# Work for the first pair of rows moved from two linear attentions into the phases ahead of them

**Trace summary.** The page is one execution under the profiler, slowest core; times in us unless marked ns, Lnnn a source line. Parts: engine busy times, 40 slices in busy tenths (PEclk is TensorE's granted clock), DMA queues, the critical chain, the costliest instruction groups (busy, mean ns, idle before and its releaser), DMA issues. The chain is left out here.

```text
span 1503.2 us, 29184 instructions
## 1 busy us (share of the span) xinstructions
PE 1376.5 (92%) x10530; PEld 1008.3 (67%) x10530; DVE 923.1 (61%) x2219; ACT 588.0 (39%) x900; POOL 101.3 (7%) x95
## 2 busy tenths in 40 slices
PE   4899998999989999989999799999599999999598
PEld 1455455555567666658888788888388877777475
DVE  6866556676647787766649544343376683567743
ACT  1111111111169999965433422232054433344452
POOL 0000000000010000006330520000000003000000
PEclk9999999999999999999999899999799999999699
DMA  8977778878640000001013100000300302113101
GB/s 249 313 265 233 227 246 253 275 259 276 217 119 31 2 2 2 3 30 49 1 35 138 56 1 1 1 1 1 90 1 1 96 19 73 41 31 112 29 28 41
DMA packets 90370, 144.67 MB, mean 96 GB/s; under 512 B 21786, under 2 KB 26394, under 8 KB 90250
## 3 DMA queue, kind: packets, MB, share of 16 engines
q1 hardware_dynamic: 85094, 130.95, 26.9%
q10 hardware_dynamic: 5156, 12.08, 2.6%
HBM read 134.76 MB, written 8.24 MB: 95 GB/s over the span
## 5 line engine op out<-in xcount | busy, mean ns | idle before, releaser
L386 PE MATMUL banks<-raw,oh_d 128*64 128x512 f32 (+1 forms) x720 | 194.0, 614 | 31.4 <-DMA raw<-in_edge_attr_dram 31.3
L300 DVE TENSOR_SCALAR oh_s<-iota_s,src_f 128x1250 bf16<-128x1250 f16 x360 | 195.7, 544 | 0.6 <-issue 0.6
L298 DVE TENSOR_SCALAR oh_d<-iota_s,dst_f 128x64 f32<-128x64 f16 x360 | 90.4, 251 | 106.6 <-PE banks L386 75.1
L381 PEld LDWEIGHTS banks<-oh_s,oh_d 128*64 128x64 bf16 (+1 forms) x1080 | 67.0, 113 | 126.2 <-issue 111.1
L381 PE MATMUL banks<-oh_s,oh_d 128*64 128x418 bf16 (+1 forms) x1080 | 133.2, 352 | 12.4 <-DVE oh_s L300 12.4
L1071 DVE SCALAR_TENSOR_TENSOR er<-er,counts 125x500 f32<-125x500 f32 x160 | 101.1, 675 | 40.8 <-ACT er L1058 39.3
L1045 ACT ACTIVATE er<-banks,five 125x1000 f32<-125x1000 f32 x100 | 109.1, 1091 | 21.8 <-PE banks L991 19.5
L1058 ACT ACTIVATE er<-er,five 125x1000 f32<-125x1000 f32 x100 | 112.3, 1124 | 0.0
L1004 PE MATMUL banks<-er,vs 125*32 125x250 f32 x1600 | 104.5, 378 | 1.5 <-DVE er L1071 1.5
L386 PEld LDWEIGHTS banks<-raw,oh_d 128*64 128x64 f32 (+1 forms) x720 | 51.6, 138 | 57.0 <-issue 42.0
L587 PE MATMUL banks<-moe_v2h,moe_ht 128*125 128x512 f32 x240 | 79.5, 406 | 0.0
(11 more groups left out here) (500 smaller groups left out, 3341.4 us busy)
## 6 DMA issues: line engine op xcount, KB each, us to landing
raw<-in_edge_attr_dram SPq DMA_DIRECT2D x360, 256.0 KB, 5.8
gn_all<-in_f_w_dram SPq DMA_DIRECT2D x8, 512.0 KB, 7.3
edge_counts<-cst ACTq DMA_DIRECT2D x5, 610.4 KB
gn_cin<-edge_counts SPq DMA_DIRECT2D x10, 305.2 KB
rows_x<-in_x_dram ACTq DMA_DIRECT2D x10, 250.0 KB
edge_sums<-es ACTq DMA_DIRECT2D x10, 250.0 KB
gn_ein<-edge_sums SPq DMA_DIRECT2D x10, 250.0 KB
out_dram<-rows_z SPq DMA_DIRECT2D x10, 250.0 KB
```

The lines of the kernel that those rows point to most:

```text
L298: dve.tensor_scalar(oh_d[:, c, 0:hi - lo], iota_s[:, t * P + lo:t * P + hi], dst_f[:, ds(g, 1)], None, ALU.is_equal)
L300: dve.tensor_scalar(oh_s[:, c, 0:N], iota_s[:, 0:N], src_f[:, ds(g, 1)], None, ALU.is_equal).then_inc(s_oh[c], 8)
L381: pe.matmul(banks[lo:hi, 4 * s + b, 0:SW], oh_db[:, 2 * j + w, 0:hi - lo], oh_s[:, 2 * j + w, b * SW:(b + 1) * SW], start=start, stop=stop ...
L386: ins = pe.matmul(banks[lo:hi, 4 * s + 3, :], oh_d[:, 2 * j + w, 0:hi - lo], raw[:, NS * half + 2 * j + w, :], start=start, stop=stop, ski ...
```

**Timings so far.**

| | us |
|---|---|
| median of three runs | 1504.27 (1501.26 to 1504.55) |
| profiled execution, its own time | 1505.42 |
| span of its trace | 1503.2 |
| TensorE busy in the span | 1376.5 (92%) |
| TensorE busy from 668.00 to 676.05 (border to mix0) | 3.38, granted clock 0.58 |
| TensorE busy from 1065.00 to 1083.00 (border to mix1) | 2.19, granted clock 0.60 |
| TensorE busy from 676.00 to 700.00 | 24.00, granted clock 1.00 |

**Task.**

```python
# layer 0
xn = layernorm(x)
x = x + graph_attention(xn, edges) + mix0(xn)       # mix0: linear attention
x = x + experts(layernorm(x))                       # 8 experts, top 2, and a shared one
# layer 1
xn = layernorm(x)
x = x + graph_convolution(xn, edge_attr, edges) + mix1(xn)
x = x + pooled_experts(x)

def mix1(x):
    xn = layernorm(x) * ln_gamma + ln_beta          # mix0 has no such norm of its own
    q, k, v = split(xn @ qkv_w.T + qkv_b)           # 8 heads of 64
    q, k = elu(q) + 1, elu(k) + 1
    kv = einsum("bhnd,bhne->bhde", k, v)
    out = einsum("bhnd,bhde->bhne", q, kv) / (einsum("bhnd,bhd->bhn", q, k.sum(2)) + eps)
    return out @ out_w.T + out_b + x
```

**Patch.**

`MixKeys` now holds the `Normed` object of the following mix block, the buffers of its rows and the loads of gamma and beta. Rows, transposes, `high` and `low` of its first pair are called in the attention phase (for mix0, into PSUM banks 4 and 5) and in the experts phase (for mix1, into banks 0 and 1, with rows called between two hidden tiles of the last pair). The statistics of the last pair of rows are called at the start of mix1 (`last_stats`, `last_roots`); the ninth tile's part is called before the last output has ended. `later=True` marks semaphores that live on beyond the border. Three buffers of the experts are given to mix1's rows, and two buffers of mix0 share memory (`inv = sq`). Two classes without use are removed.

```diff
@@ -591,17 +538,19 @@
 class Normed:
-    def __init__(self, k, sb, name, x, mean, rstd, ident, bank, affine=None):
+    def __init__(self, k, sb, name, x, mean, rstd, ident, bank, affine=None, start=None, later=False):
         self.k, self.x, self.mean, self.rstd, self.ident, self.bank = k, x, mean, rstd, ident, bank
+        self.start = bank if start is None else start
         self.affine = affine
         self.xn = sb(f"{name}_xn", [P, 2, D], F32)
         self.hi = sb(f"{name}_hi", [128, KT, 2, P], F32R)
         self.lo = sb(f"{name}_lo", [128, KT, 2, P], F32R)
-        self.s_xn = k.sem(f"s_{name}_xn")
-        self.s_aff = k.sem(f"s_{name}_aff")
-        self.s_xt = k.sem(f"s_{name}_xt")
-        self.s_hi = k.sem(f"s_{name}_hi")
-        self.s_lo = k.sem(f"s_{name}_lo")
+        self.s_xn = k.sem(f"s_{name}_xn", later=later)
+        self.s_aff = k.sem(f"s_{name}_aff", later=later)
+        self.s_xt = k.sem(f"s_{name}_xt", later=later)
+        self.s_hi = k.sem(f"s_{name}_hi", later=later)
+        self.s_lo = k.sem(f"s_{name}_lo", later=later)
     def parts(self):
         return self.hi, self.lo
@@ -626,12 +575,12 @@
         for h in range(2):
             pe.wait_ge(self.s_xn, 2 * i + h + 1)
             for c in range(KT):
-                ins = pe.transpose(self.k.banks[:, self.bank + h, c * P:(c + 1) * P],
+                ins = pe.transpose(self.k.banks[:, (self.bank if i else self.start) + h, c * P:(c + 1) * P],
                                    self.xn[:, h, c * 128:(c + 1) * 128], self.ident[:P, :P])
             ins.then_inc(self.s_xt, 1)
-    def psum(self, h):
-        return self.k.banks[:, self.bank + h, 0:KT * P].rearrange("p (c n) -> p c n", n=P)
+    def psum(self, i, h):
+        return self.k.banks[:, (self.bank if i else self.start) + h, 0:KT * P].rearrange("p (c n) -> p c n", n=P)
     def high(self, act, i, used=None, value=0, step=0, halves=(0, 1)):
...
@@ -829,13 +729,55 @@
 class MixKeys:
-    def __init__(self, k, name, wqkv):
+    def __init__(self, k, name, wqkv, x, mean, rstd, ident, start=None, affine=None, stats=None, room=False, place=()):
         self.shelf = k.shelf(f"{name}_", high=True)
         self.source = wqkv.rearrange("(c p) f -> p c f", p=128)
         self.wk = self.shelf.weights("wk", [128, KT, D])
         self.wv = self.shelf.weights("wv", [128, KT, D])
         self.w = Split(k, f"{name}w", halves(self.source[:, :, D:2 * D], self.wk)
                        + halves(self.source[:, :, 2 * D:], self.wv), later=True)
+        rows = [self.shelf(nm, [P, D], F32) for nm in ("gamma", "beta")] if affine else None
+        self.room = []
+        def roomy(nm, shape, dt):
+            self.shelf(f"{nm}_room", [128, 1256], F32)
+            self.room.append(self.shelf.at)
+            return k.nc.alloc_sbuf_tensor_at(f"{name}_{nm}", shape, dt, offset=self.shelf.at)
+        place = iter(place)
+        def placed(nm, shape, dt):
+            self.shelf.spans.append(next(place))
+            return k.nc.alloc_sbuf_tensor_at(f"{name}_{nm}", shape, dt, offset=self.shelf.spans[-1][0])
+        self.xt = Normed(k, roomy if room else placed if stats else self.shelf, f"{name}k", x, mean, rstd, ident, 0, rows, start, later=True)
+        self.affine = list(zip(rows, affine)) if affine else []
+        self.s_aff = k.sem(f"s_{name}_aff", later=True)
+        self.stats = PairStats(k, self.shelf, "st2", x, *stats, later=True) if stats else None
+    def load(self, sp):
+        self.w.load(sp)
+        for out, source in self.affine:
+            sp.dma_start(out[:, :], source.partition_broadcast(P)).then_inc(self.s_aff, 16)
+    def rows(self, dve):
+        if self.affine:
+            dve.wait_ge(self.s_aff, 16 * len(self.affine))
+        self.xt.rows(dve, 0)
+    def last_roots(self, act):
+        if self.stats:
+            self.stats.root(act, NP - 1, 0)
+            self.stats.root(act, NP - 1, 1)
+    def last_stats(self, dve):
+        if self.stats:
+            self.stats.tile(dve, NT - 1)
+            self.stats.first(dve, NP - 1)
+            self.stats.second(dve, NP - 1)
+            self.stats.third(dve, NP - 1)
 class NodeSums:
@@ -921,11 +863,12 @@
         TOTAL = NP * NU
         AHEAD, RING = 3, 5
         HI = float(np.exp(np.float32(5.0)))
-        mixed = MixKeys(k, "mix0", mix_wqkv)
+        mixed = MixKeys(k, "mix0", mix_wqkv, x, mean, rstd, ident, 4, room=True)
         added = NodeSums(k, y[:P, :, :], ones_in)
         early.rest(sb)
         kh, kl, qh, ql = early.kh, early.kl, early.qh, early.ql
-        counts = [early.counts] + [sb(f"counts{i}", [P, NT, 2, P], U16) for i in range(1, NP - 1)] + [early.cst]
+        counts = [early.counts] + [nc.alloc_sbuf_tensor_at(f"counts{i + 1}", [P, NT, 2, P], U16, offset=at)
+                                   for i, at in enumerate(mixed.room)] + [early.cst]
         er = sb("er", [P, RING, 2, 4 * P], F32)
         so = sb("so", [128, 2, 4 * P], F32)
         zr = sb("zr", [P, 2, 2, 4], F32)
...
@@ -1034,6 +977,8 @@
                     values(m)
                     if m >= 7 and m % UNITS == 2:
                         back(m - 3)
+            pe.wait_ge(s_r, TOTAL - 1)
+            mixed.xt.transposes(pe, 0)
             back(TOTAL - 1)
         @block.scalar
@@ -1057,6 +1002,7 @@
                 act.wait_ge(s_r, n + 1)
                 act.activation(er[:, n % RING, :, :], er[:, n % RING, :, :], ACT.Exp,
                                bias=five[:, 1:2]).then_inc(s_e, 1)
+            mixed.xt.high(act, 0)
         @block.vector
         def _(dve):
@@ -1117,7 +1063,10 @@
                     out(n - 2)
                 if n >= 9 and n % UNITS == 4:
                     divide(n - 5)
+                if n == TOTAL - 9:
+                    mixed.rows(dve)
             out(TOTAL - 1)
+            mixed.xt.low(dve, 0)
             divide(TOTAL - 1)
             dve.wait_ge(s_on, HP * NP)
             for t in range(NT - 2, NT):
...
@@ -1357,7 +1301,7 @@
                         act.wait_ge(s_ba, max(t - 2, 1))
                     act.activation(sq[:, t % 2, :], y[:, t, :], ACT.Square).then_inc(s_bs, 1)
-            xt.high(act, 0)
+            early.last_roots(act)
             if bias:
                 act.wait_ge(s_row, landed)
             for i in range(NP):
@@ -1410,13 +1354,10 @@
         @block.vector
         def _(dve):
-            if affine:
-                dve.wait_ge(s_aff, 32)
-            xt.rows(dve, 0)
+            early.last_stats(dve)
             if base:
                 dve.tensor_scalar(ab[:, 0, :], base[1][:, :], 1.0, None, ALU.add)
                 dve.tensor_tensor(ab[:, 1, :], base[0][:, :], base[1][:, :], ALU.mult).then_inc(s_ab, 1)
-            xt.low(dve, 0)
             for i in range(NP):
                 if i + 1 < NP:
                     xt.rows(dve, i + 1)
...
@@ -1586,6 +1528,12 @@
         pool.memset(self.sel_raw[:, :, :], 0.0).then_inc(self.s_zero, 1)
         pool.memset(self.vb[2][:, :], 0.0).then_inc(self.s_zero, 1)
+    def give_rows(self):
+        for span in self.turned:
+            self.shelf.spans.remove(span)
+        return self.turned
     def selector(self, act):
         act.wait_ge(self.s_small, 48)
         act.copy(self.sel[:, :, :], self.sel_raw[:, :, :]).then_inc(self.s_sel, 1)
...
@@ -1640,7 +1588,9 @@
     EX, FT = 8, 12
     v1, vs1, v2, vg, vb, sel_r, b1, xt = (early.v1, early.vs1, early.v2, early.vg, early.vb, early.sel, early.b1, early.xt)
     w, late = early.w, early.late
-    mixed = MixKeys(k, "mix1", mix_wqkv)
+    mixed = MixKeys(k, "mix1", mix_wqkv, x, mean, again, ident, affine=affine, stats=(mean, rstd, again),
+                    place=early.give_rows())
+    stats = mixed.stats
     with k.shelf("moe_") as sb, ExitStack() as ctx:
         def sem(nm):
             return k.sem(f"s_moe_{nm}")
...
@@ -1737,6 +1686,8 @@
                     hidden(i, q)
                 if i + 1 < NP:
                     xt.transposes(pe, i + 1)
+                else:
+                    mixed.xt.transposes(pe, 0)
                 output(i, 0)
                 if i + 1 < NP:
                     gate(i + 1)
@@ -1781,8 +1732,7 @@
                 if i + 1 < NP:
                     xt.high(act, i + 1, s_h, FT * i + FT)
                     weights_exp(i + 1)
-            stats.root(act, NP - 1, 0)
-            stats.root(act, NP - 1, 1)
+            mixed.xt.high(act, 0, s_h, FT * NP)
         @block.vector
         def _(dve):
@@ -1864,20 +1814,25 @@
                         stats.second(dve, i - 1)
                     if i and q == 8:
                         stats.third(dve, i - 1)
+                    if i + 1 == NP and q == 10:
+                        mixed.rows(dve)
                 if i + 1 < NP:
                     xt.low(dve, i + 1)
+                else:
+                    mixed.xt.low(dve, 0)
                 finished(i, 0)
                 if i + 1 < NP:
                     choose(i + 1)
-                finished(i, 1)
```

(50 more changed lines are left out.)

**Forecast.** The prediction took borders between blocks, where TensorE stands still, as the bound. From 1504.3 us it subtracted 4.0 (mix1) and 0.5 (mix0) to reach 1499.8 us, 8 in 10 between 1494.0 and 1503.8.

**After the run.** About level: a run takes 0.34% less time than it did.

The changed kernel took 1500.63 us (median of 20 runs, 1494.40 to 1503.61), the kernel before 1504.05 us (median of 20 runs beside them, 1498.01 to 1511.59). The ratio is 0.9966, 95% interval 0.9951 to 0.9982: faster by 0.34%, about 5 us; the two medians alone differ by 3.4 us.

The account below looks back on a forecast made before the run.

Parts of the forecast that it names:

- All of it leaves the gap, but most is not kept.: Border before mix1: TensorE's 20 us standstill all leaves the gap, keys and values start some 17 us earlier; most is lost.
- The row loads, estimated 2.4 us earlier.: Mix1's other row loads, holding VectorE and ScalarE until 1087.90: 2.4 us earlier without the two broadcasts ahead of them.
- The rows between hidden tiles, estimated 3.2 us.: Inside the experts: TensorE waits for four operations on the last pair's rows (0.75 us each) before its transposes, 3.2 us.
- The lower clock ahead of the queries, estimated 1.5 us.: Mix1's queries: 1.5 us taken off the 5.6 us gain for a lower clock after TensorE's new idle time behind the values.
- Mix1 in all, estimated 4.0 us.: Second border: queries at 1091.6 instead of about 1097.2, 5.6 us, less 1.5 for the clock; about 4 us stay.
- Mix0, estimated 0.5 us.: First border: of 4 us for rows, transposes and rounding, node sums, low halves and low clock leave a 0.5 us gain.

**Why the prediction was right, and where its terms were not.**

The prediction was 1499.8 us in a range of 1494.0 to 1503.8, faster; 1500.63 us was measured. It expected the whole gap at mix1 to be emptied, most of that to be lost again at the queries, and some 4 us to stay. This mechanism held. That the sum came within 1 us is in part luck: in the trace mix1's stretch gained 6.1 us and not 4.0, and the stretch behind mix1 lost 2.3 us that the sum did not have.

**The main cause.** The loads of gamma and beta, two of five broadcasts, left mix1's block. Before, VectorE waited 10.07 us for beta; keys, values and queries followed one behind the other, and the queries started without a wait at 1097.05 us in the trace. With that wait gone, the limit is the next one: the queries need a split of their weights on VectorE, which stands behind the block's other row loads. With two broadcasts fewer in the queue these let VectorE go on (the release) 13.0 us after the block's first operation, 18.6 before. That the early loads carry the gain, and not the computation that was moved, is shown by the kernel that has only these two loads early and all computation where it was: 1501.14 us, ratio 0.9967 (0.9947 to 0.9987), against 0.9966 (0.9951 to 0.9982) for the whole change. In the traces the stretch from the experts' last selector product to mix1's first sums product takes 59.2 us before, 53.0 with the whole change, and 50.1 with the loads alone. No run separates the wait for beta from the shorter queue. Before the change the split was done at 1094.65, so without the earlier release the queries could have started some 2 to 3 us earlier (an estimate from these rows).

**"All of it leaves the gap, but most is not kept."** Right. From the experts' last addition to the first keys product it is 2.7 us, 19.9 before. But that addition comes 5.1 us later in the trace, so the keys start 12.2 us earlier, and the queries only 7.3. TensorE stood 5.84 us ahead of the queries.

**The row loads, estimated 2.4 us earlier.** This term was mis-sized: they released VectorE 4.1 us earlier in the trace, although the block began 1.5 us later. The prediction gave no working for it; two broadcasts of 250 KB in 2.4 us would be some 210 GB/s. The queue's last stretch before the release moved 122 GB/s, and at that rate they take 4.2 us (estimates from the trace's sizes and rate). What limits them is shown by the run in which the other three broadcasts go to 128 partitions and not 125: the release came 9.1 us after the block's first operation, the stretch ahead of it had a DMA share of 0.95 at 295 GB/s where it had been 0.33 (5.3 of 16 engines) at 122 GB/s, and the kernel took 1491.86 us, ratio 0.9914 (0.9893 to 0.9935). With 125 rows about a third of the engines work, and the loads issued behind wait too: the output weights landed 11.7 us after their issue, 7.4 with 128 rows. The Trainium skill, "DMA: Bandwidth & Descriptors", section "Why a DMA increments its semaphore by 16 and not by 1", says that a transfer is spread over the largest number of engines, up to 16, that divides the slowest dimension of both its sides; worked out from that rule, as an estimate, 125 rows go to 5 engines and 128 to 16. This case's trace agrees: 0.33 of 16 engines is 5.3. The query bias, 512 pieces of 4 bytes that landed last, is not the cause: issued first, it left the release at 12.9 us.

**The rows between hidden tiles, estimated 3.2 us.** Mix1's first rows are normalized inside the experts, and TensorE waits for them. The waits and transposes cost 3.06 us, as estimated. What was missed is the clock behind them: after waits of 0.87 and 0.81 us the output products ran at 0.63 us each and not 0.39 until 1051.97, another 1.6 us, and the granted clock of 1045 to 1052 was 0.76. So moving this computation cost 4.7 us on the path, and 6.1 to 6.2 in three other traces with the same code there, where the lower clock lasted longer. Putting the rows at the start of the last pair moved the wait (2.44 us, 3.8 us lost with the clock) and gained nothing on the changed kernel: ratio 0.9980 (0.9961 to 0.9999).

**The lower clock ahead of the queries, estimated 1.5 us.** Measured 1.5 us: counted from the last selector product of the experts, the queries start 7.66 us earlier than before and the first sums product 6.14, and between them the clock is at the lower level for the first third of the query products. In two other traces with the same code there (the kernel with the query bias issued first, and the one with mix0's first pair put back) it was 2.3 to 2.4 us. With the wait down to 1.98 us, in the run with 128 partitions, the clock stayed at 1.00.

**Mix1 in all, estimated 4.0 us.** 6.1 us by the traces before and after. But the stretch took 55.3 and 55.4 us in the same two other traces, 3.8 to 3.9 us less than before. The difference is the clock, which stayed low for longer there: over the output products of the experts the granted clock was 0.90 and 0.89 in those two from 7 us after the waits on, and 1.00 in the changed kernel's trace.

**Mix0, estimated 0.5 us.** 1.8 us in the two traces of before and after, 0.6 us by the means of five traces with this part and three without it (158.9 and 159.5 us), whose ranges overlap. The reasons held: the last division came 0.83 us later, the keys ran at the lower level, and the first values product stood where it had been (15.48 and 15.46 us after the attention's last copy). With mix0's part alone put back the ratio was 0.9993 (0.9975 to 1.0012), which would make this part worth 4 us; the intervals overlap that of the whole change, and no trace shows where 4 us could lie. With mix1's computation put back the ratio is 0.9966 with mix0's part and 0.9967 without it. Whether a part of the 4 us is real stays open.

**What the sum left out.** From mix1's last addition to the end the kernel before took 272.5 us in its only trace; the seven others took 274.3 to 276.1. In the trace of the changed kernel 1.6 us of it is the clock at sixteen transposes of the graph's weights and the products behind them, at full rate in the trace before; in the kernel with mix1's computation put back these ran at full rate too, and its stretch was still 274.3. If this follows from the change or is chance can't be told from one trace of before.

**What to carry to other kernels.**

Before computation is moved ahead of a border, look for the load that the second or third consumer behind it waits for: work taken out of the gap can only shift the wait there, and taking bytes out of that queue can be the whole gain at none of the cost. Count on how many engines a broadcast lands: a DMA share near a third while a wait lasts was the sign here, and three partitions more let the release come 4 us earlier. Short waits put between products can cost TensorE more than their length, when the clock falls behind them: here 1.6 us or more on top of 3.06.

**What the runs showed of the hardware that I had not expected.**

Two waits of TensorE under 0.9 us each, with four transposes between, were followed by products at the lower clock (0.63 us each, then 0.39), for under 4 us in the changed kernel's trace and for near 7 us in three others with the same code. One wait of 1.98 us, ahead of the queries in the run with 128 partitions, left the clock at 1.00. So the length of a wait alone does not tell what it costs.

The clock also moves single executions by more than the change did. The stretch from mix0's last addition to the experts' last selector product has the same code in seven of the traces, and took 217.7 us in three of them, 222.0, 222.6, and 224.2 in two. Set product by product against the changed kernel, the longer ones lose time in steps of 1.5 to 3 us at two or three places. The columns are: stretch, its us, busy us of PE, PEld, DVE, ACT and POOL with the number of instructions, granted clock, DMA share, GB/s. The first two rows are the changed kernel, the last two (the same times, not quite the same products) the kernel with row loads to 128 partitions:

```profile
880.00:930.00 50.00, 49.46 (x289) 41.26 (x288) 21.23 (x80) 13.15 (x31) 0.00 (x0) 1.00 0.00 1
930.00:980.00 50.00, 49.44 (x305) 41.90 (x304) 21.61 (x72) 14.16 (x34) 0.00 (x0) 1.00 0.00 1
```
```profile
880.00:930.00 50.00, 49.44 (x279) 41.02 (x278) 18.93 (x64) 13.16 (x31) 0.00 (x0) 0.93 0.00 1
930.00:980.00 50.00, 49.01 (x295) 41.39 (x294) 22.18 (x74) 14.52 (x35) 0.00 (x0) 0.97 0.01 1
```

The granted clock of these stretches is 1.00 and 1.00 in one and 0.93 and 0.97 in the other, at nearly the same busy time of TensorE (49.46 and 49.44 us, 49.44 and 49.01). For a change of 5 us in 1500, stretches between events therefore say more than two spans.
